# Gated cross-attention with routed experts: routing's Newton steps, normalised rows and rank sums moved to POOL, batch 3 projected while batch 0 is routed, slot fill cut into 16 pieces, PE fed from the start

## The edit

The tables of steps change. The routing of batches 0 to 2 is spread over more steps; VectorE still forms the variance and the seed of the reciprocal root, and POOL does the Newton steps, the normalised rows, the token numbers and the running count of choices (`carry`). The place of a token is formed from fewer and smaller operations. The two rounds of scatter come at step 40 of the period, the residual store at step 51. Batch 3 is loaded and normalised in batch 0's last steps and projected at steps 14 to 32 of the next batch. The slot fill becomes 16 DMAs over steps 12 to 63, and the context values of batches 1 to 3 come separately. In the prelude the statistics of batches 2 and 3 stand ahead of the maxima, PE starts with 28 products of the identity with itself, waits for the projection weights later, and takes the projections of batch 1 with more units between them. The last batch's routing keeps Newton on VectorE.

```diff
-    if p == 44 and c < STEPS:
+    if p == 28 and c < STEPS:
         yield "bias_x", c // PERIOD
-    for b, start in PROJECT_FROM.items():
-        for name in PROJECT_AT.get(c - start, []):
+    for b, at in PROJECT_AT.items():
+        for name in at.get(c, []):
             yield name, b
-    if c == FILL_AT:
-        yield "fill", 0
+    if c in FILL_AT:
+        yield "fill", FILL_AT.index(c)
+    if c in CTX_V_AT:
+        yield "ctx_v", CTX_V_AT[c]
     if c == WEIGHTS_AT:
         yield "weights", 0
     if c in LAST_EARLY:
         yield LAST_EARLY[c], B - 1
-PROJECT_FROM = {2: 12, 3: 104}
-PROJECT_AT = {0: ["ctx_load"], 3: ["ctx_cut"], 4: ["xn"], 5: ["ctx_store"], 12: ["xn_t0"], 14: ["xn_t1"], 16: ["prj_m0"],
-              18: ["prj_m1"], 19: ["lo_q"], 20: ["prj_m2"], 22: ["prj_m3"], 23: ["lo_k", "qk_store"], 24: ["prj_v0"],
-              26: ["prj_v1"]}
-FILL_AT, WEIGHTS_AT = 40, 150
-
-ROUTE_AT = {9: ["attn_t0"], 10: ["attn_t1"], 11: ["proj0"], 12: ["stats0"], 13: ["proj1"],
-            14: ["stats1"], 15: ["variance"], 16: ["newton"], 17: ["newton"], 18: ["newton"], 19: ["norm0"],
-            20: ["norm1"], 22: ["x1_t0"], 24: ["x1_t1"], 25: ["router"], 26: ["router_t"], 27: ["softmax", "top2"],
-            28: ["expert_of"], 31: ["ranks"], 32: ["scatter"]}
-assert sum(step == ["newton"] for step in ROUTE_AT.values()) == NEWTON
+PROJECT_AT = {
+    2: {2: ["ctx_load"], 8: ["ctx_cut"], 9: ["ctx_store"], 11: ["xn"], 15: ["xn_t0"], 17: ["xn_t1"], 19: ["prj_m0"],
+        21: ["prj_m1"], 24: ["lo_q"], 25: ["prj_m2"], 27: ["prj_m3"], 28: ["lo_k", "qk_store"], 29: ["prj_v0"],
+        31: ["prj_v1"]},
+    3: {40: ["ctx_load"], 42: ["ctx_cut"], 43: ["ctx_store"], 46: ["xn"], 52: ["xn_t0"], 54: ["xn_t1"],
+        PERIOD + 14: ["prj_m0"], PERIOD + 16: ["prj_m1"], PERIOD + 17: ["prj_m2"], PERIOD + 19: ["prj_m3"],
+        PERIOD + 24: ["lo_q"], PERIOD + 25: ["lo_k", "qk_store"], PERIOD + 30: ["prj_v0"], PERIOD + 32: ["prj_v1"]}}
+FILL_AT = (12, 13, 14, 15, 26, 27, 30, 31, 44, 45, 46, 47, 60, 61, 62, 63)
+CTX_V_AT = {PERIOD + 12: 2, PERIOD + 28: 3}
+WEIGHTS_AT = 150
+
+ROUTE_AT = {9: ["attn_t0"], 10: ["attn_t1"], 11: ["proj0"], 13: ["proj1"], 14: ["stats0"], 16: ["stats1"],
+            17: ["variance", "norm"], 24: ["x1_t0"], 25: ["x1_t1"], 27: ["router"], 28: ["router_t"], 29: ["softmax"],
+            30: ["top2"], 32: ["expert_of"], 34: ["ranks"], 40: ["scatter0", "scatter1"], 51: ["residual"],
+            52: ["xd_free"]}
...
-                 9: ["last_x1_t"], 10: ["router", "router_t", "softmax", "top2", "expert_of", "ranks", "scatter"]}
+                 9: ["last_x1_t"], 10: ["router", "router_t", "softmax", "top2", "expert_of", "ranks", "scatter0", "scatter1",
+                      "residual"]}
...
-                n = NSLOT // P // 4
+                n = NSLOT // P // len(FILL_AT)
                 sp.dma_start(slot_dram.rearrange("(n p) c -> p n c", p=P)[:, piece * n:(piece + 1) * n, :],
                              empty[:, :].rearrange("p (o c) -> p o c", o=1).to_broadcast([P, n, ROW])) \
                     .then_inc(empty_out, 16)
...
+            load_group(0, 3)
             store_qk(1, (1,))
-            load_group(0, 3)
             sp.dma_start(b_row[:, :], b_proj.broadcast_to([P, C])).then_inc(consts_in, 16)
             sp.dma_start(bias_row[:, :], bias.broadcast_to([P, C])).then_inc(consts_in, 16)
             sp.dma_start(w_p[:, :, :], w_projT.rearrange("(k p) n -> p k n", p=P)).then_inc(consts_in, 16)
+            load_ctx_v(1)
...
                         elif what == "fill":
-                            for b in range(1, B):
-                                load_ctx_v(b)
-                            for piece in range(4):
-                                fill_slots(piece)
+                            fill_slots(n)
+                        elif what == "ctx_v":
+                            load_ctx_v(n)
...
+            def newton(slots):
+
+                at = slice(slots[0], slots[-1] + 1)
+                link(pool.tensor_tensor(root_t[:, at], rstd[:, at], rstd[:, at], ALU.mult))
+                link(pool.tensor_tensor(root_t[:, at], root_t[:, at], var[:, at], ALU.mult))
+                link(pool.tensor_scalar(root_t[:, at], root_t[:, at], -0.5, 1.5, ALU.mult, ALU.add))
+                link(pool.tensor_tensor(rstd[:, at], rstd[:, at], root_t[:, at], ALU.mult))
+
             pool.wait_ge(xn_done, 1)
             cut_ctx(0)
             pool.memset(v_ones[:, :, :, D:2 * D], 1.0)
+            pool.wait_ge(var_done, 1)
+            for _ in range(NEWTON):
+                newton(range(2 * QT, B * QT))
             cut_ctx(1)
-            pool.wait_ge(vctx_in, 16)
+            pool.wait_ge(vctx_in[0], 16)
             pool.wait_ge(v_out, 2)
             for g in range(G):
...
                             pool.wait_ge(pv_done, pv.at(-1 - 2 * KT))
                             if n % G == 0:
-                                pool.wait_ge(vctx_in, 16 * B)
+                                pool.wait_ge(vctx_in[n // G], 16)
                                 pool.wait_ge(misc_free, turn.at())
                             set_v(n // G, n % G)
                         elif what == "turn_max":
                             pool.wait_ge(shift_in[(n - 1) % G], (i + ((n - 1) // G + 1)) * (2 * 16 * NPART))
                             cut_max()
-                        elif what == "scatter":
-                            rt.step()
-                            pool.wait_ge(empty_out, 4 * 16)
-                            pool.wait_ge(slot_done, rt.at())
-                            hold(0)
+                        elif what == "norm":
+
+                            pool.wait_ge(var_done, n + 2)
+                            pool.wait_ge(misc_free, turn.at())
                             for k in range(TOPK):
-                                for t in range(QT):
-                                    pool.indirect_dma_start(
-                                        out=slot_dram, out_offset=bass.IndirectOffsetOnAxis(
-                                            ap=slot_u[:, t, k:k + 1], axis=0),
-                                        in_=xd[:, t, :], in_offset=None,
-                                        bounds_check=NSLOT - 1, oob_is_err=False).then_inc(scattered[k], 16)
-
-                            pool.wait_ge(xd_done, rt.at())
+                                if n:
+                                    pool.wait_ge(scattered[k], n * (QT * 16))
+                            for _ in range(NEWTON):
+                                newton(range(QT))
+                            for t in range(QT):
+                                ins = pool.tensor_scalar(xd[:, t, 0:C], x_sb[:, n * QT + t, :], meanvar[:, t, 0:1],
+                                                         rstd[:, t:t + 1], ALU.subtract, ALU.mult)
+                            ins.then_inc(x1_done, 1)
+                            copy(xd[:, :, C + TOPK], token_no[:, n * QT:(n + 1) * QT])
+                        elif what == "ranks" and n < B - 1:
+
+                            pool.wait_ge(misc_ready, turn.at())
+                            for t in range(QT):
+                                link(pool.tensor_tensor(carry[:, :], carry[:, :], hot[:, t, :], ALU.add))
+                            touch(6).then_inc(carry_done, 1)
+                        elif what == "scatter0":
+                            pool.wait_ge(empty_out, len(FILL_AT) * 16)
+                            pool.wait_ge(slot_done, n + 1)
+                            if n < B - 1:
+                                link(pool.tensor_scalar(xd[:, :, C:C + TOPK], top[:, :, 0:TOPK], tanh_g[:, 1:2], None,
+                                                        ALU.mult))
+                            else:
+                                hold(0)
+                            scatter(0)
+                        elif what == "scatter1":
+                            scatter(1)
+                        elif what == "residual":
+                            if n == B - 1:
+                                pool.wait_ge(xd_done, 1)
                             hold(5)
-                            rows = x_sb[:, bass.ds(i * QT + n * QT, QT), :]
+                            rows = x_sb[:, n * QT:(n + 1) * QT, :]
                             pool.tensor_tensor(rows, rows, spread(bias_row, QT), ALU.add).then_inc(res_done, 1)
-                            pool.wait_ge(res_done, rt.at())
+                            pool.wait_ge(res_done, n + 1)
                             hold(1)
-                            pool.dma_start(out[bass.ds(i * T + n * T, T), :].rearrange("(q p) c -> p q c", p=P),
+                            pool.dma_start(out[n * T:(n + 1) * T, :].rearrange("(q p) c -> p q c", p=P),
                                            rows).then_inc(res_out, 16)
+                        elif what == "xd_free" and n == B - 2:
                             for k in range(TOPK):
```

(160 more changed lines are left out.)

2 lines of the change are left out of this document (1 added, 1 removed).

## The computation

```python
def _L0_xattn_ref(x, context, w_qkv, w_proj, b_proj):
    qkv = (x @ w_qkv.T).reshape(B, N, 3, H, D).transpose(2, 0, 3, 1, 4)
    kv = context.reshape(B, N_c, 2, H, D).transpose(2, 0, 3, 1, 4)
    k = jnp.concatenate([kv[0], qkv[1]], axis=2)
    v = jnp.concatenate([kv[1], qkv[2]], axis=2)
    attn = jax.nn.softmax(jnp.einsum('bhnd,bhmd->bhnm', qkv[0] * scale, k), axis=-1)
    out = jnp.einsum('bhnm,bhmd->bhnd', attn, v).transpose(0, 2, 1, 3).reshape(B, N, C)
    return out @ w_proj.T + b_proj

scores = softmax(xf @ router_w)                    # in _L0_ffn_ref
expert_weights, top_experts = top_k(scores, 2)
for k in range(2):       # each expert takes its first `capacity` tokens of choice k
    y = _dispatch_compute(xf, top_experts[:, k], w1, w2, capacity)   # gelu between w1 and w2
    out = out + y * expert_weights[:, k][:, None]

x = x + tanh(g_xattn) * _L0_xattn_ref(_layernorm(x), ctx, ...)
x = x + tanh(g_ffn) * _L0_ffn_ref(_layernorm(x), ...)
```

## The kernel as it stood

| | |
|---|---|
| median of 3 runs | 794.03 us (783.05 to 806.17) |
| profiled execution | 785.15 us, span 783.4 us |
| PE busy | 695.5 us (89%), mean granted clock 0.876 |
| DVE, ACT, POOL busy | 477.0 (61%), 443.7 (57%), 247.2 us (32%) |
| granted clock, 60 to 110 us (end of the prelude) | 0.73 |
| 110 to 196 us (batch 0) | 0.90 |
| 196 to 245 us (batch 0 routed) | 0.95 |
| 245 to 300 us (batch 3 projected in its second half) | 0.79 |
| 300 to 360 us | 1.00 |
| 360 to 420 us | 0.69 |
| 420 to 480 us | 1.00 |
| 480 to 530 us (last groups) | 0.62 |
| 626 to 783 us (experts) | 0.98 |

### Its profile

One profiled execution on the slowest core, in us unless ns is written; L12 is line 12 of the kernel. 1 busy time (PEld: TensorE's weight loads), 2 busy tenths in 40 slices (PEclk: granted clock), 3 DMA queues, 4 the chain that ended last, 5 costly groups with the idle time before them and its releaser, 6 DMA issues.

```text
span 783.4 us, 12735 instructions
## 1 busy us (share of the span) xinstructions
PE 695.5 (89%) x4792; PEld 380.3 (49%) x4792; DVE 477.0 (61%) x762; ACT 443.7 (57%) x790; POOL 247.2 (32%) x286
## 2 busy tenths in 40 slices
PE   4976999997999989998899999999229999999994
PEld 2533343432433333443233433333228989999894
DVE  6667795794688845788559788200714545455540
ACT  1412686784666746766458866467306655556650
POOL 5240051310203642020711111700253546654443
PEclk9985799995997969999559998579659999999998
DMA  7696065493045261544522400202041644644212
GB/s 256 178 220 110 29 117 95 139 284 73 6 57 96 80 112 55 116 61 131 120 37 39 50 1 9 75 1 80 28 150 70 162 103 103 161 117 145 53 23 27
DMA packets 48572, 73.83 MB, mean 94 GB/s; under 512 B 6604, under 2 KB 31797, under 8 KB 48520
## 3 DMA queue, kind: packets, MB, share of 16 engines
q1 hardware_dynamic: 41800, 63.52, 33.7%
q0 software_dynamic: 6720, 9.61, 6.2%
HBM read 46.33 MB, written 27.36 MB: 94 GB/s over the span
## 4 chain that ended last, share of the span: by engine, by line
PE 70%; DVE 13%; POOL 5%; issue 4%; DMA 3%; ACT 2%; SPq 2%; another core or an unknown queue 1%; POOLq 0%; DVEq 0%; ACTq 0%
PE ps L1364 17%; PE ps L1382 15%; PE ps L1525 12%; PE ps L1537 11%; DVE mx L994 7%; PE ps L1281 5%; PE ps L1236 2%; PE ps L1287 2%; PE ps L1425 1%; POOL slot_rows L689 1%; DMA gates<-g_ffn 1%; ACT pexp L833 1%; PE ps L1416 1%; DMA q<-neg_parts 1%
## 5 line engine op out<-in xcount | busy, mean ns | idle before, releaser
L994 DVE TENSOR_REDUCE mx<-ps 128x1 f32<-128x1024 f32 x256 | 311.1, 1223 | 117.5 <-PE ps L1236 105.9
L833 ACT ACTIVATE pexp<-ps 128x512 f32<-128x512 f32 x512 | 279.0, 598 | 114.0 <-PE ps L1364 96.9
L1364 PE MATMUL ps<-q,k 50*128 50x512 f32 x512 | 221.6, 507 | 8.7 <-DMA q<-neg_parts 4.1
L1236 PE MATMUL ps<-k,q 48*128 48x512 f32 x512 | 208.3, 500 | 16.3 <-DVE mx L994 15.2
L1382 PE MATMUL ps<-pexp,v_ones 128*32 128x256 f32 x2048 | 187.5, 443 | 2.5 <-ACT o_t L839 2.1
L1364 PEld LDWEIGHTS ps<-q,k 50*128 50x128 f32 x512 | 89.8, 210 | 123.0 <-ACT pexp L833 69.4
L1236 PEld LDWEIGHTS ps<-k,q 48*128 48x128 f32 x512 | 85.0, 209 | 35.3 <-DVE mx L994 31.8
L1382 PEld LDWEIGHTS ps<-pexp,v_ones 128*32 128x32 f32 x2048 | 42.9, 114 | 109.1 <-issue 90.7
L897 ACT ACTIVATE hid<-ps 128x512 f32<-128x512 f32 x64 | 38.3, 599 | 90.4 <-PE ps L1525 84.1
L1537 PE MATMUL ps<-w_hi,hid_hi 128*128 128x256 f32 x256 | 72.5, 283 | 0.0
L1537 PE MATMUL ps<-w_hi,hid_lo 128*128 128x256 f32 x256 | 72.1, 281 | 0.0
(11 more groups left out here) (151 smaller groups left out, 738.0 us busy)
## 6 DMA issues: line engine op xcount, KB each, us to landing
w_raw<-w SPq DMA_DIRECT2D x16, 1024.0 KB, 7.4
k<-k_parts SPq DMA_DIRECT2D x90, 128.0 KB, 5.2
q<-q_parts SPq DMA_DIRECT2D x90, 64.0 KB, 4.6
slot_rows<-empty SPq DMA_DIRECT2D x4, 1036.0 KB, 14.3
xe<-slot_rows SPq DMA_DIRECT2D x7, 518.0 KB, 4.0
ctxk<-ctx_kT SPq DMA_DIRECT2D x4, 512.0 KB, 4.6
v_stash<-ctx_v SPq DMA_DIRECT2D x4, 512.0 KB, 6.4
k_parts<-ctx_hi SPq DMA_DIRECT2D x4, 512.0 KB, 5.4
```

The costliest lines, as they stand in the source:

```text
L833: act.activation(buf[:, 2 * pair + j, :], scores_bank(st.n), ACT.Exp).then_inc(exp_done, 1)
L994: dve.reduce_max(mx[:, u // SLOTS_PER_GROUP % 2, at:at + 1], bank(2 * (u % 2), 2).rearrange("p a t -> p (a t)"), AX_X).then_inc(max_done, 1)
L1236: mm = pe.matmul(bank(2 * (u % 2) + at), q6[rows, col, qt * P:(qt + 1) * P], k6[rows, col, at * 512:(at + 1) * 512], start=True, stop=True)
L1364: pe.matmul(scores_bank(st.n), k6[rows, col, kt * P:(kt + 1) * P], q6[rows, col, :], start=True, stop=True).then_inc(st_ready, 1)
```

## Forecast, written ahead of the run

Attention was taken as bound by TensorE and its granted clock. Savings of 11, 9, 8, 5 and 6 us, less 6 us allowed for new waits, sum to 33 us off 794.03: 761 us, range 735 to 793.

## Measured

Change in run time: -3.6%.

| | before | after |
|---|---|---|
| median of 10 runs | 794.41 us (775.53 to 812.19) | 757.43 us (746.39 to 767.32) |
| ratio of the times | | 0.9636, 95% interval 0.953 to 0.9742 |
| profiled execution, span | 785.15, 783.4 us | 760.54, 758.8 us |
| PE busy | 695.5 us (89%) | 690.0 us (91%) |
| DVE, ACT, POOL busy | 477.0, 443.7, 247.2 us | 463.7, 442.9, 273.5 us |

A forecast was written before the change was run, and what follows sets the result against it.

The forecast's parts named there:

- The price of the half clock: Attention, TensorE: 10 us at half clock lose 4.1 us; about 120 us at half clock there are worth some 49 us.
- The slot fill and the context loads: Attention: they delay the shift rows; removing PE's 4.1 us wait and the half-clock stretch behind it (7 us) saves 11 us.
- Batch 3's projection: Projecting during batch 0's routing removes most of a 3.7 us wait for normalised rows and 9 us of half clock: 9 us.
- The prelude: Ahead of attention: some 5 us of statistics and Newton steps move, reordered projections hide part of the maxima waits: 8 us.
- Routing off VectorE and spread: Routing of three batches: about 5 us of idle time, and perhaps one of three slow stretches, 6 us more.
- New waits on POOL: POOL must take the Newton steps without delaying value blocks or shift rows; 6 us allowed for new waits.
- Last routing and experts: The stages after attention: they stay as they are, with no gain counted.

## Review

### Why the prediction was right

Forecast were 761 us, 735 to 793; measured were 757.43 us, against 794.41 before. The direction and the size held. Three of the terms did not, and that their errors cancelled is luck.

**The main cause: the new tables of steps keep DMA traffic and projections away from the moments where TensorE would wait for them, and the clock stays up longer.** With all tables at their old steps the changed kernel took 780.79 us, 23 us more; with the old prelude besides 789.83, of which 28 us go when the new tables are put in (761.76). Time at half clock fell from 220 to 159 us over the runs of the two kernels, worth 24 of the 41 us between their mean times at the 0.39 us that each costs. That a wait gone takes a half-clock stretch with it is shown for the slot fill; for the other parts it is argued.

*The price of the half clock, a loss of 4.1 us in each 10 us at clock 0.50, was right.* It came from two windows of the trace before; lines through the runs of either kernel give 0.38 and 0.39 us for each us. The Trainium skill, in "TensorE: Matmul & The Clock Gate", Terms, estimates the penalty as the throttled time times one minus the clock's share, which would be 0.5; by that the estimate for 61 us is 31 us. The measurement decides: 0.39. Matmuls did not take twice the time at half clock: in the kernel with batch 3 projected late, eight value products took 1.01 us at clock 0.50 and 0.57 at 1.00.

*The slot fill and the context loads: 11 us forecast, 11 us measured.* With the fill in four pieces again and the context values of batches 1 to 3 loaded in the same step, the kernel took 768.22 us against 757.43. The trace showed both halves of the price: 6.5 us of TensorE waiting for the shift rows (the row maxima, which go back into q by a small DMA; 8.34 us from issue, with the DMA engines full) and about 20 us at 1.2 GHz behind it, with PE busy 10.00 of 10 us at clock 0.50. The Trainium skill, in "TensorE: Matmul & The Clock Gate", section "HAM oscillation — how this bites in real kernels", describes this: a wait for data throttles the clock again, and the work behind the wait starts at the low rate. The trace agrees: 6.5 us of wait, then clock 0.50.

*Batch 3's projection: 9 us forecast, 10 us measured, by another way and loosely.* With it put back to its old steps the kernel took 767.42 us, with four runs from 756 to 787. The forecast counted on a wait of 3.7 us for the normalised rows, and that wait did not come back in this run. What came back is that the transposes of its rows stand in the half-clock stretch behind batch 0's scatter, where four of them take 1.05 us and not 0.6. Six groups around it sum to 4.4 us more. The four runs also had 184 us at half clock on average against 159; as they lie between 152 and 226 us, it is not shown that the late projection causes that. So the number is right and the wait that it was built on is not shown.

*The prelude: 8 us forecast, 4 us measured.* This is a term that was mis-sized. With the old prelude in the changed kernel it took 761.76 us. The wait of 5 us for the row maxima did go (5.2 us with the old prelude, 1.3 us with the new one), but the statistics that stood behind the maxima were put on the chain ahead of them, and the first score matmul of attention began at 67.7 us, only 1.3 us earlier than before. The 28 products that feed TensorE from the start shortened the first eight projection products from 6.39 to 3.70 us, and no gain from them was seen: without them the kernel took 755.45 us.

*Routing off VectorE and spread: 11 us forecast, none seen in the time.* The forecast was 5 us of idle time and 6 us for one slow stretch that would go with it, and the second step failed. With Newton and the normalised rows on VectorE again the kernel took 758.41 us, and with the old spacing besides 753.65 us. The idle time that the spacing removes is real: 7.3 us against 2.1 in the second groups of batches 1 to 3, in which the routing falls. But it lies in pieces of at most 2.3 us, and no slow stretch came back with them: the four runs with the old spacing had 143 us at half clock on average against 159, worth 6 us the other way, which hid the idle time. With runs that spread over 21 us this difference in the clock is not told from chance.

*New waits on POOL: 6 us allowed, almost none found.* TensorE waits 0.5 us for POOL's normalised rows of the routing, and 0.5 us for batch 3's. The sum of 33 us came out near the 37 us measured by luck: the prelude was 4 us too high and the routing 11, the allowance of 6 us was not needed, and some 12 us of the gain stand in no term as measured.

*Last routing and experts were left out rightly:* 41.5 us before and 41.7 after, 199.2 and 199.2 us.

What stays open: single parts (fill 11, batch 3 10, prelude 4) add up to 25 of the 37 us between the medians, or 41 between the means. The kernel after was not run beside these, and the kernel before took 791.0 to 798.6 us beside them and not 794.41, so each figure is uncertain by a few us. Taken off one after another the tables are 23 us, the prelude 9, and what is left 1 to 8. Part of this may lie in how the parts act together, as the same prelude is worth 4 us with the new tables and 9 us with the old ones, but with four runs each that is not shown. With tables and prelude undone, so that the shorter place arithmetic and the few steps moved to POOL were left, the kernel took 789.83 us beside 791.0 us of the kernel before; neither was run alone.

### What to carry to other kernels

Where TensorE bounds the time, price a wait with the half-clock stretch behind it: here 6.5 us of wait cost about as much again in the 20 us that followed, so seven large DMAs in the wrong step (four of about 1 MB and three of 512 KB) were worth 11 us. Look at what else is on the DMA queues when a small transfer gates the matmuls, and cut large background transfers into pieces spread over many steps. Work moved from VectorE to POOL in a kernel that TensorE bounds gave nothing that the runs could show (757.43 us against 758.41). When executions differ by several per cent, compare the time at half clock before comparing times.

### What the runs showed of the hardware

In every routed batch of the kernel after, and in batches of the others whose traces were read, the end of the scatter (eight indirect DMAs issued on POOL) comes with a stop of ScalarE that has no releaser in the trace. In the kernel before the same stop is 3.71 us at 384 us and 3.15 us at 499 us. The chain of waits of the kernel after, in batch 3:

```profile
475.82 1.07 ACT pexp L879 x2
476.90 3.87 another core or an unknown queue
...
480.85 0.60 ACT pexp L879
```

Its timeline there (start, us, engine; in brackets the idle time before and its end):

```profile
479.10 0.97 POOL L664 DMA_INDIRECT slot_rows<-xd,slot_u  x1 [0.30 <-issue]
...
480.85 1.74 ACT L879 ACTIVATE pexp<-ps 128x512 f32<-128x512 f32 x3 [3.95 <-remote]
481.50 0.79 PE L1405 MATMUL ps<-q,k 50*128 50x512 f32 x1 [3.37 <-ACT pexp L879]
```

ScalarE is idle 3.95 us, until the last indirect DMA has been issued; PE waits 3.37 us for it, and its clock stays at 0.50 from there to 520 us. Stops of ScalarE of this kind, 1.73, 2.97 and 3.95 us long, stand at the beginning of the three half-clock stretches that are left in batches 1 to 3. In the first two the clock had already fallen when the stop began, so that they cause it is not shown. What holds ScalarE was not tested.

The low clock surprised by its length: in attention of the kernel after it stays at 0.50 for 20 to 41 us at a time, most of it with PE busy 10.00 of 10 us. Its total differs between executions of the same kernel, which gives most of their spread: the time at half clock runs from 133 to 188 us over the runs of 746 to 767 us.

The granted clock of the profile does not show every slow start: the first eight projection products took 6.39 us without the feed and 3.70 us with it, and it reads 1.00 from 10 to 20 us in both traces.
